# A two-layer decoder kernel: memory layer output formed as channel rows in column tiles, decay bars in unused rows, gate columns by transposes, and a new instruction order

**Profiler page.** How to read it: one execution, slowest core, us unless ns; L and a number is a source line. 1 busy time by engine, 2 the same in 40 slices (tenths; PEclk the granted TensorE clock), 3 DMA queues, 4 the chain that set the end, 5 groups by cost and what they waited for, 6 DMA issues and landing times.

```text
span 848.1 us, 15194 instructions
## 1 busy us (share of the span) xinstructions
PE 787.7 (93%) x6103; PEld 529.7 (62%) x6171; DVE 573.0 (68%) x1470; ACT 355.4 (42%) x641; POOL 150.0 (18%) x231
## 2 busy tenths in 40 slices
PE   9999999999999889999989999999999979988485
PEld 6766556755676756578754666677556756657233
DVE  2458634762476779968889945466356675788786
ACT  3854213342263237573338433244352233483162
POOL 5011102100015210031420020100026120014200
PEclk9999999999999999999999999999999999999698
DMA  9700000010010000111000030000000000000000
GB/s 354 277 2 1 1 1 0 2 26 2 1 51 26 27 2 2 34 67 51 26 1 1 2 98 1 3 1 2 1 1 1 2 2 2 1 1 2 0 25 26
DMA packets 12742, 23.80 MB, mean 28 GB/s; under 512 B 768, under 2 KB 7040, under 8 KB 12416
## 3 DMA queue, kind: packets, MB, share of 16 engines
q1 hardware_dynamic: 12672, 22.82, 7.8%
HBM read 20.72 MB, written 2.10 MB: 27 GB/s over the span
## 4 chain that ended last, share of the span: by engine, by line
PE 75%; DVE 15%; issue 4%; ACT 3%; POOL 2%; DMA 1%; SPq 0%; DVEq 0%; ACTq 0%; POOLq 0%
PE bank L758 13%; PE bank L568 6%; PE bank L576 5%; PE bank L602 5%; PE bank L623 4%; PE bank L856 4%; PE bank L1097 3%; PE bank L1059 3%; PE bank L554 3%; PE bank L768 3%; PE bank L744 2%; PE bank L837 2%; PE bank L803 2%; PE bank L706 2%; PE bank L561 2%
## 5 line engine op out<-in xcount | busy, mean ns | idle before, releaser
L2084 POOL TENSOR_TENSOR rstd<-rstd,minus_half 128x2 f32<-128x2 f32 x56 | 42.7, 763 | 472.5 <-DVE rstd L1195 472.4
L758 PE MATMUL bank<-work,f0w 128*128 128x512 f16 x512 | 115.5, 379 | 0.1
L758 PEld LDWEIGHTS bank<-work,f0w 128*128 128x128 f16 x512 | 49.3, 98 | 58.8 <-issue 1.6
L1405 DVE SCALAR_TENSOR_TENSOR work<-bank,work 128x512 f16<-128x512 f32 x64 | 42.7, 685 | 48.4 <-ACT work L1907 48.3
L1907 ACT ACTIVATE work<-bank 128x512 f16<-128x512 f32 x64 | 37.0, 597 | 67.1 <-PE bank L758 51.0
L554 PE MATMUL bank<-bar_upper,identb 128*128 128x512 bf16 x201 | 57.7, 398 | 6.9 <-ACT work L1932 2.7
L623 PE MATMUL bank<-work 128*128 128x256 f32 x208 | 50.0, 381 | 0.4 <-DVE work L1302 0.4
L1945 ACT ACTIVATE work<-bank 128x512 f32<-128x512 f32 x32 | 19.1, 596 | 60.9 <-PE bank L856 60.9
L1270 DVE TENSOR_REDUCE small<-bank 128x1 f32<-128x512 f32 (+3 forms) x32 | 18.7, 586 | 35.2 <-PE bank L604 32.2
L623 PEld LDWEIGHTS bank<-work 128*128 128x128 f32 x208 | 38.0, 190 | 7.0 <-issue 1.7
L554 PEld LDWEIGHTS bank<-bar_upper,identb 128*128 128x128 bf16 x235 | 22.3, 103 | 32.0 <-issue 9.2
(11 more groups left out here) (303 smaller groups left out, 1776.1 us busy)
## 6 DMA issues: line engine op xcount, KB each, us to landing
work<-in_mask SPq DMA_DIRECT2D x4, 1024.0 KB, 10.3
xT<-in_xT SPq DMA_DIRECT2D x4, 512.0 KB, 4.8
ctxT<-in_ctxT SPq DMA_DIRECT2D x4, 512.0 KB, 4.8
perf_w<-in_k SPq DMA_DIRECT2D x3, 512.0 KB, 10.1
perf_w<-in_perf_w SPq DMA_DIRECT2D x1, 1536.0 KB, 6.4
x<-in_x SPq DMA_DIRECT2D x2, 512.0 KB, 14.1
ctx<-in_w SPq DMA_DIRECT2D x2, 512.0 KB, 12.2
work<-in_w SPq DMA_DIRECT2D x1, 1024.0 KB, 11.9
```

Of the source, the lines that this page charges most:

```text
L758: ins = nc.tensor.matmul(u.bank[:, :], f0w1[:, k, m * P:(m + 1) * P], s.h1[part][:, k, :], start=(k == 0 and part == 0), stop=(k == NF - 1 ...
L1405: low_part(what, m, dst, number + m, lambda o, x, hi: nc.vector.scalar_tensor_tensor(out=o, in0=x, scalar=0.0, in1=hi, op0=ALU.max, op1=AL ...
L2084: nc.gpsimd.tensor_tensor(s.rstd[:, two], s.rstd[:, two], minus_half[:, 0:2], ALU.pow).then_inc(s.rstd_made.sem, 1)
```

**Timings so far.**

- time, median of 3 executions: 850.7 us (850.16 to 853.18)
- span of the profiled execution: 848.1 us
- PE busy: 787.7 us (93%)
- PEld busy: 529.7 us (62%)
- DVE busy: 573.0 us (68%)
- ACT busy: 355.4 us (42%)
- POOL busy: 150.0 us (18%)
- chain that ended last: PE 75%, DVE 15%, issue 4%, ACT 3%
- mean granted TensorE clock: 0.980 of full speed

**Computes.**

```python
def _L1_xattn_ref(q, k, v, Wi_w, Wi_b, Wf_w, Wf_b, gn_w, gn_b):   # memory layer, k = v = ctx
    gate_in = jnp.concatenate([q, k, v], axis=-1)
    itilde = jnp.einsum('bsd,hd->bhs', gate_in, Wi_w) + Wi_b[None, :, None]
    ftilde = jnp.einsum('bsd,hd->bhs', gate_in, Wf_w) + Wf_b[None, :, None]
    csum = jnp.cumsum(jax.nn.log_sigmoid(ftilde), axis=-1)
    Fmat = csum[..., :, None] - csum[..., None, :]
    F_act = jnp.where(tril_mask, Fmat, -jnp.inf)
    Dtilde = F_act + itilde[..., None, :]
    max_d = jnp.max(Dtilde, axis=-1, keepdims=True)
    D = jnp.exp(Dtilde - max_d)
    Ctilde = jnp.einsum('bhid,bhjd->bhij', qh, kh) * D / TAU
    maxit = jnp.maximum(jnp.abs(jnp.sum(Ctilde, axis=-1, keepdims=True)), jnp.exp(-max_d))
    Htilde = jnp.einsum('bhij,bhjd->bhid', Ctilde, vh) / (maxit + 1e-06)
    # group norm over the 32 channels of each head, times gn_w, plus gn_b

x = _layernorm(x + _L0_attn_ref(x, ...))                 # causal attention
x = _layernorm(x + _L0_xattn_ref(x, ctx, ctx, mask, ...)) # masked cross attention
x = _layernorm(x + _L0_ffn_ref(x, ...))                  # +-1 weights, 256-1024-1024-256
x = _layernorm(x + _L1_attn_ref(x, ...))                 # linear attention with relu features
x = _layernorm(x + _L1_xattn_ref(x, ctx, ctx, ...))      # the memory layer
x = _layernorm(x + _L1_ffn_ref(x, ...))                  # 8-bit activations, ternary weights, width-3 convolution
```

**Change tried.** In the memory layer the output matmuls become 32 matmuls per sequence with the value columns of one head as the stationary operand (32 columns wide) and 128 tokens moving. Four heads write four row groups of one bank through column tiles. Two copies by ScalarE bring the result to SBUF, and for each token tile two fp32 matmuls of 132 columns with a constant matrix turn it back to token rows. The first channel of each head is restored there as minus the sum of the other 31, since the values are centred.

The triangular bar of the decay is no longer a matmul of its own: bars stand in rows of the gate parts and of a second constant (`head_tile`) that were zero. The gate columns of a token tile are 14 transposes per sequence instead of 12 accumulating matmuls; VectorE joins them with five small operations before ScalarE's exponential. The rows of token scales in the last sublayer are made by transposes instead of matmuls by the identity. GpSimd builds the new constants at the start. Both TURNS and KEEP are new: KEEP has 38 extra matmuls instead of 235.

```diff
 # TensorE
-            pe.wait_ge(*s.key_gates.at(n))
-            pe.wait_ge(*s.gates_final.at(n))
-            pe.wait_ge(*s.diagonals.at(n))
+            pe.wait_ge(*s.part1.at(n))
+            pe.wait_ge(*s.floors.at(n))
             eye8 = ident[0:LH, 0:LH]
-            nc.tensor.matmul(per_later, ones[0:LH, :], s.dM.unsqueeze(2).broadcast_to([LH, NT - 1, NT - 1, LH]), ...)
-            for v in range(NT - 1):
-                nc.tensor.matmul(per_later[:, v:NT - 1, v, :], s.it[0:LH, v * P:(v + 1) * P], ...)
-            nc.tensor.matmul(u.bank[:, 9 * LH:12 * LH], minus_ones[:, :], s.dM.rearrange("p c h -> p (c h)"), ...)
+            def turned(kind, t, row):
+                at = raw_col[kind, t]
+                return nc.tensor.transpose(u.bank[:, at:at + LH], row, eye8)
+            for t in range(1, NT):
+                turned("edge", t, s.negM[0:LH, t * P - 1:t * P].broadcast_to([LH, P]))
             for t in range(NT):
-                ins = nc.tensor.matmul(u.bank[:, col["e", t]:col["e", t] + LH], s.nmd[0:LH, t * P:(t + 1) * P], eye8, ...)
+                here = slice(t * P, (t + 1) * P)
+                turned("key", t, s.it[0:LH, here])
+                if t > 0:
+                    turned("largest", t, s.negM[0:LH, here])
+                ins = turned("floor", t, s.nmd[0:LH, here])
...
                 nc.tensor.matmul(u.bank[:, :], head_row[:, h, :], s.parts[:, 1, :], start=True, stop=False)
                 for t in range(NT):
-                    nc.tensor.matmul(u.bank[:, t * P:(t + 1) * P], s.parts[:, 0, t * P:(t + 1) * P], head_row[:, h, :],
-                                     start=False, stop=False)
-                nc.tensor.matmul(u.bank[:, :], identb[:, :], bar_upper[:, :, :].rearrange("p a b -> p (a b)"),
-                                 start=False, stop=True).then_inc(u.filled, 1)
+                    ins = nc.tensor.matmul(u.bank[:, t * P:(t + 1) * P], s.parts[:, 0, t * P:(t + 1) * P], head_tile[:, h, :],
+                                           start=False, stop=(t == NT - 1))
+                ins.then_inc(u.filled, 1)
...
+                if h in (6, 7):
+                    k = h - 6
+                    yield f"mlstm.outT{k}"
+                    u = s.banks["mlstm", n, "out_T", k]
+                    claim(s, n, f"mlstm.outT{k}", u)
+                    pe.wait_ge(*s.decayed.at(n, k * LHT + LHT - 1))
+                    for t in range(NT):
+                        here = slice(t * P, (t + 1) * P)
+                        for i in range(LHT):
+                            ins = nc.tensor.matmul(u.bank[LD * i:LD * i + LD, here], s.l_v1[:, t, k * LHT + i, 1:LV1],
+                                                   s.cT[:, k * LHT + i, here], start=True, stop=True, tile_position=(0, LD * i),
+                                                   skip_group_check=True)
+                    ins.then_inc(u.filled, 1)
...
-                pe.wait_ge(*s.decayed.all(n))
-                values_ = s.l_v1[:, t, :, :].rearrange("p a b -> p (a b)")
-                for h in range(LH):
-                    more = 2 if h < LH - 1 else 1
-                    ins = nc.tensor.matmul(u.bank[:, h * LV1:(h + more) * LV1], s.cT[:, h, t * P:(t + 1) * P],
-                                           values_[:, h * LV1:(h + more) * LV1], start=True, stop=True)
+                for k in range(NC):
+                    pe.wait_ge(*s.banks["mlstm", n, "out_T", k].read)
+                for k in range(NC):
+                    ins = nc.tensor.matmul(u.bank[:, k * WD:(k + 1) * WD], s.memory_T[:, k, t * P:(t + 1) * P],
+                                           memory_back[:, :, :].rearrange("p a b -> p (a b)"), start=True, stop=True)
                 ins.then_inc(u.filled, 1)
             def token_row(u, column):
                 for t in range(NT):
-                    ins = nc.tensor.matmul(u.bank[:, t * P:(t + 1) * P], column[:, t:t + 1].broadcast_to([P, P]), ident[:, :],
-                                           start=True, stop=True)
+                    ins = nc.tensor.transpose(u.bank[:, t * P:(t + 1) * P], column[:, t:t + 1].broadcast_to([P, P]), ident[:, :])
 # VectorE
-            for t in range(1, NT):
-                ins = nc.vector.tensor_scalar(s.dM[:, t - 1, :], ident[0:LH, 0:LH], s.negM[0:LH, t * P - 1:t * P], None, ALU.mult)
+            yield "mlstm.cols"
+            later = NT - 1
+            m = vec.mark(nc.vector.tensor_copy(s.edge, raw("edge", 1, later)))
+            dve.wait_ge(*m)
+            for t in range(1, NT):
+                at = col["w", t, 0]
+                vec.mark(nc.vector.tensor_tensor(s.cols[:, at:at + t * LH].rearrange("p (v h) -> p v h", h=LH), raw("key", 0, t),
+                                                 s.edge[:, t - 1:t, :].broadcast_to([P, t, LH]), ALU.add))
+            nc.vector.tensor_tensor(s.cols[:, col["f", 1]:col["f", 1] + later * LH].rearrange("p (t h) -> p t h", h=LH),
+                                    raw("largest", 1, later), s.edge, ALU.subtract).then_inc(s.gates_joined.sem, 1)
 # ScalarE
-            nc.scalar.activation(s.cols, u.bank[:, 0:N_COLS], ACT.Exp).then_inc(u.emptied, 1)
+            nc.scalar.activation(s.cols[:, 0:at], s.cols[:, 0:at], ACT.Exp)
+            nc.scalar.activation(s.cols[:, at:at + NT * LH], u.bank[:, floor:floor + NT * LH], ACT.Exp).then_inc(u.emptied, 1)
...
+            for k in range(NC):
+                yield f"mlstm.outT{k}"
+                u = s.banks["mlstm", n, "out_T", k]
+                act.wait_ge(*u.full)
+                nc.scalar.copy(s.memory_T[:, k, :], u.bank[:, :]).then_inc(u.emptied, 1)
 # GpSimd, at the start, one after the other
+        pool.wait_ge(*gps.mark(nc.gpsimd.memset(head_tile[:, :, :], 0.0)))
+        for r in range(0, 3 * 32, 32):
+            pool.wait_ge(*gps.mark(nc.gpsimd.affine_select(
+                out=head_tile[r:r + 2 * LH, :, :], in_=head_tile[r:r + 2 * LH, :, :], pattern=[[0, LH], [1, P]],
+                compare_op=ALU.is_ge, fill=NEG, base=LH - r, channel_multiplier=-1)))
...
+        for each in streams:
+            pool.wait_ge(*gps.mark(nc.gpsimd.memset(each.parts[:, :, :], 0.0)))
...
+        pool.wait_ge(*gps.mark(nc.gpsimd.memset(memory_back[:, :, :], 0.0)))
 # The order of the streams on each engine, and the extra matmuls (235 in 82 places before, 38 in 26 places after)
-    "tensor":
-        "a8 b1 a4 b1 a6 b2 a2 b1 a13 b3 a1 b4 p1 a2 b1 a3 b2 a4 b1 a2 b1 a1 b1 a6 b1 a2 b1 a4 b1 a4 b2 a3 b1 a2 b2 a2 "
+    "tensor":
+        "a5 b1 a6 b2 a7 b2 a1 b1 a1 b1 a13 b3 p1 a1 b1 a2 b2 a3 b1 a1 b1 a9 b1 a2 b1 a3 b1 a2 b1 a5 b2 a4 b1 a2 b1 a2 b1 "
...
-    "quant.topT 0 0": 9, "quant.row2 0 0": 8,
-    "quant.topT 0 1": 10, "quant.row2 0 1": 9, "quant.down3 0 1": 6, "self.score2 1 0": 1,
-    "mlstm.xT0 1 0": 3, "mlstm.xT1 1 0": 10,
+    "quant.turn0 1 1": 3, "quant.turn1 1 1": 1, "quant.hidden0 1 1": 1, "quant.taps0 1 0": 1, "quant.topT 1 1": 7,
+    "quant.row2 1 1": 2
```

More of the change, by code:

```diff
@@ L37 @@
     "tensor":
[8 rows of a table removed]
-    "vector":
[11 rows of a table removed]
-    "scalar":
[8 rows of a table removed]
[8 rows of a table added]
+    "vector":
[10 rows of a table added]
+    "scalar":
[7 rows of a table added]
     "gpsimd":
-        "a7 b3 a5 b4 a4 b2 a1 b2 a1 b1 a5 b1 a2 b3 a2 b2 a2 b1 a1 b4 a1 b1 a2 b1 a4 b2 a2 b3 a1 b4 a4 w1 b1 a1 b4 a5 "
-        "b1 a2 b12 a2 b2",
+        "a7 b2 a3 b2 a2 b3 a4 b3 a1 b1 a1 b1 a5 b1 a2 b3 a2 b2 a2 b1 a1 b3 a1 b1 a3 b2 a4 b2 a1 b2 a1 b5 a3 b2 a1 b1 a1 "
+        "b1 w1 b1 a1 b1 a6 b12 a1 b1 a1 b1",
     "sync":
-        "w2 a2 w4 b1 a1 w1 a1 b3 w1 a2 b1 a4 b2 a1 b4 a2 b2",
+        "w1 a1 w2 b1 w1 a1 b1 w1 b1 w1 a1 w1 b1 a1 w1 a2 b1 a3 b1 a2 b6 a2 b1",
 }
 KEEP = {
[19 rows of a table removed]
[6 rows of a table added]
 }
@@ L240, in build @@
     ones = sb("ones", [P, P])
-    minus_ones = sb("minus_ones", [LH, P])
     upper = sb("upper", [P, P])
@@ L245, in build @@
     head_row = sb("head_row", [P, LH, P], BF16)
+    head_tile = sb("head_tile", [P, LH, P], BF16)
     performer_block = sb("performer_block", [P, HALF // 2, 2, PV1])
@@ L250, in build @@
     centring = sb("centring", [P, P])
+    memory_back = sb("memory_back", [P, LHT, LV1])
     minus_half = sb("minus_half", [P, NT * LH])
@@ L302, in stream @@
         s.p_sums = tile("p_sums", [P, NT - 1, PAIRS, 32])
-        words = 11536
+        words = 11328
         s.work = Region(tile("work", [P, words]), words)
@@ L329, in stream @@
         s.it, s.negM = s.gm[:, 0, :], s.gm[:, 1, :]
+        s.memory_T = w.tensor[:, 0:2 * T].rearrange("p (k t) -> p k t", k=NC)
         s.csum, s.nmd = w.cut(T, parts=40), w.cut(T, parts=40)
@@ L340, in stream @@
         s.cols = s.small[:, 0:16 * LH]
-        s.dM = s.small[0:LH, 224:248].rearrange("p (c h) -> p c h", h=LH)
+        s.edge = s.small[:, 224:248].rearrange("p (t h) -> p t h", h=LH)
         s.l_den = s.small[:, 128:128 + LH]
@@ L377, in stream @@
```

(144 more changed lines are left out.)

**Forecast.** The prediction took TensorE to bound the kernel, busy 787.7 of 848.1 us with 75% of the chain. Its sum was 850.7 - 27 - 5 + 2 = 821 us, between 802 and 837 us.

**Effect.** The kernel now needs 2.8% less time.

The changed kernel takes 827.7 us (826.75 to 829.15) against 851.9 us (850.16 to 854.53) of the kernel before in the same comparison, four executions each. The ratio is 0.972, 95% interval 0.9698 to 0.9743: 2.8% faster.

What follows compares the result with a forecast made beforehand.

Steps and rivals of the forecast that it cites:

- 36 us of TensorE work go away: Whole kernel: output matmuls, bars, scale rows and gate columns together take 36 us less of TensorE.
- the bars: Memory layer decay: dropping 32 bar matmuls, priced at 11.5 us per 29 records, saves 12.7 us of TensorE.
- The output: Memory layer output: 256 records, about 31 us, give way to column tiles and turns back, about 8.5 us each; 14 us less.
- Gate columns: Memory layer gates: 96 small records become 56, saving about 5 us of TensorE.
- Scale rows: Token scales in the last sublayer: 64 records become 32, saving 4.4 us of TensorE.
- three quarters of it reach the end, 27 us: Whole span: of 36 us taken off TensorE, 27 us shorten the time, since VectorE or engine hops hold parts of the chain.
- the order and the fewer extra matmuls give 5 us: Whole span: extra matmuls fall from 235 to 38, some 57 us of TensorE, mostly standing in idle time; 5 us counted.
- 2 us for the longer way: Memory layer output: the longer path through ScalarE costs 2 us.
- The strongest way to the other side: a lower clock: Sparse stretches: fewer fillers lower the clock; TensorE 5% slower over 690 us costs 34 us, ending near 855; chance of slower 0.03.

**Why the forecast held as a total, and not in its terms.**

**Main cause of the measured outcome.** Needed TensorE work, mostly of the memory layers, was removed in an order of the streams in which TensorE is what the others wait for. Neither half pays alone. The new order and its 38 extra matmuls with the old work took 853.3 us, 0.2% more than the kernel before. All the new work in the old order, with the 235 extra matmuls of before, took 854.9 us, 0.3% more. Together they take 827.7 us, 2.8% less. With the new work in place the new order alone brings 18.3 us (836.3 us with the 235 extra matmuls kept), and the shorter list 8.3 us more. What the shorter list would bring in the old order was not run.

In the new order with the old work, 77% of the chain that ended last is TensorE, and the chain stays on it through the whole first memory layer, so what is removed comes back; with the work removed the share is 70%. In the other three memory layers of that kernel TensorE holds 37 of 41 us, 41 of 50 and 27 of 36. In the old order the share falls from 75% to 62% when the work is removed, and the time stays: the chain goes over to VectorE and GpSimd. The times agree layer by layer: in the new order the old work costs 7.4, 4.2, 5.1 and 3.8 us in the four memory layers; in the old order the removal wins 0.4, 0.7 and 0.1 us in three of them and loses 2.1 us in the second. The share does not tell all. In the third memory layer of the kernel before TensorE holds 42 of 50 us of the chain, and the removal still wins only 0.7 us there; what takes the chain in its place was read closely only for the first.

**Step: 36 us of TensorE work go away.** About 31 us did, by times from start to start. This is the term that was mis-sized: the bars, at 12.7 us from their busy time, 11.5 us for 29 records. In the chain a bar takes 0.21 to 0.22 us, so 32 of them are 6.9 us. This timeline of TensorE in the kernel before shows why:

```profile
257.13 0.38 PE L1016 MATMUL bank<-parts,head_row 128*128 128x512 bf16 x1
257.35 0.39 PE L1018 MATMUL bank<-head_row,parts 128*128 128x128 bf16 x4
257.57 0.38 PE L1020 MATMUL bank<-bar_upper,identb 128*128 128x512 bf16 x1
257.79 1.02 PE L568 MATMUL bank<-xT,perf_w 128*128 128x512 f32 x2
```

The bar (L1020) shows 0.38 us, but the next matmul starts 0.22 us after it. The busy time of a group with neighbours of other groups counts overlap twice. The Trainium skill says in "Perfetto Trace Analysis", section "Identifying the Most-Contended Engine", that matmul busy time is no good measure of how close a kernel is to its limit, since pipelined instructions look smaller in the trace. That busy time misleads holds here too, but the other way: the records, whose ends are modelled in this profile, look longer, 0.38 us for a cost of 0.22. The output was sized well, since its 16 records per token tile follow each other; they move 66 columns each, those of a head and of the next one, and 33 for the last head. In the timeline of the kernel before and then of the changed kernel:

```profile
269.67 1.87 PE L1059 MATMUL bank<-work 128*128 128x66 f32 x16
...
273.07 1.97 PE L1059 MATMUL bank<-work 128*128 128x66 f32 x16
```

```profile
264.46 1.08 PE L1044 MATMUL bank<-work 128*32 128x128 f32 x32
...
270.54 1.08 PE L1044 MATMUL bank<-work 128*32 128x128 f32 x32
...
272.44 0.72 PE L1066 MATMUL bank<-memory_back,work 128*128 128x132 f32 x4
272.99 0.61 PE L1055 MATMUL bank<-work,xT 128*128 128x132 f32 x4
```

Four token tiles took some 7.3 us of a sequence before, from start to start. Now two groups of column tiles take 2.0 us and four turns back, at 0.45 to 0.55 us from start to start, 2.0 us more: 3.3 us less, 13 us for four sequences, where 14 were forecast. Gate columns went from 2.8 us a sequence (in the chain of the old work in the new order) to 0.95 (7 us in all, 5 forecast). Scale rows lost half of their 64 records, at an estimated 0.12 us from a run of eight that shows 1.16 us (4 us, as forecast). That tiles of 32 columns work side by side is also what the Trainium skill says in "TensorEngine Tiling (Array Packing)", section "Key Properties"; here 32 records of 128 columns took 1.08 us, against 1.87 us for 16 untiled records of 66 columns.

**Step: three quarters of it reach the end, 27 us.** The amount was near, the reason incomplete. In the new order 25.7 us came back for the 31 removed, the cost of the longer way already taken off: 16.6 of 18 for bars, gate columns and scale rows, 9.1 of 13 for the output, whose way now leads through two copies by ScalarE. In the order of before nothing came back. The forecast read the share from the kernel before; in these runs it depends on the order that the work stands in. Had the lists been left as they were, the same argument would have foretold 25 us (27 less 2) where the run shows a loss of 3.

**Step: the order and the fewer extra matmuls give 5 us.** This failed. With the old work they gave nothing: 853.3 us, ratio 1.0022. With the new work they gave 26.6 us (854.9 to 827.7 us, by the ratios 1.0032 and 0.972), so their worth is in what they let the removed work do. Within the new order the number of extra matmuls does matter: none cost 4.1 us, 235 cost 8.3 us, each against the 38. The sum came near, 24 us won for 30 forecast, because this step's missing 5 us and a loss of 2 were small beside the removed work; that its share was near too, though it was reasoned from the kernel before, is luck.

**Step: 2 us for the longer way.** The direction held: the new output form returned 9.1 of the 13 us it frees. How the missing 4 us split between the copies and other waits was not taken apart.

**The strongest way to the other side: a lower clock.** The forecast feared that a TensorE slower by 5% would cost 34 us and end near 855. The clock did fall, from 0.980 to 0.942, and the kernel took 827.7 us. The changed kernel with the 235 extra matmuls of before ran at 0.972 and took 836.3 us, 8.3 us more. The forecast let a lower clock stretch all needed work; it fell only in some stretches. In part VectorE set the pace there, as from 320 to 360 us, where it is busy for 37.85 of 40 us. In part TensorE did: 24 matmuls of the chain from 303 us on took 5.32 us at a clock of 0.50 and 3.24 us with the 235 extra matmuls, and from 302 to 346 us the changed kernel took 3.5 us longer than that kernel for the same work. What the clock cost over the whole span was not measured; no run returns it without adding matmuls.

**Not forecast: the start.** GpSimd builds the new constants one after another, and its first layer norm power starts at 36.99 us instead of 34.16 in the order of before; 1.6 of these 2.8 us are left at 62 us. In the new order it starts at 35.83 us with the new constants and at 35.36 us with the old, so there it costs about 0.5 us.

**What to carry to other kernels.**

When each engine runs two streams in one fixed order, ask of a removed piece of work whether the chain stands on its engine at that place in the order in which it will run; a share of the chain over the whole span (75% here) does not tell, and the same removal paid 25.7 us in one order and nothing in the other. Nor is a new order to be judged with the old work: here it gave nothing with that and 18.3 us with the new. Price pipelined matmuls by the start of the next one and not by the group's busy time when other groups stand between. A granted clock that falls cost time here where TensorE held the chain (5.32 us for 3.24) and not where VectorE did: before matmuls are added to hold it, see which engine is waited for in that stretch, and what the added matmuls cost in the others.

**What was not expected of the hardware.**

A lowered clock over more of the span went with a faster kernel: 0.942 at 827.7 us, against 0.972 at 836.3 us with more extra matmuls and otherwise the same program. The lower clock is not what made it faster; the extra matmuls cost more than the clock gave back. And turning an 8 x 128 row by a transpose is cheap: 14 of them took 0.95 us in the chain of the changed kernel, against 2.8 us for the 24 records of the matmuls that they replaced.
